# Reordering the narrow attention pipeline: value product before the second scores, projections and statistics further ahead

## What was changed

TensorE's order in a pass becomes: peak transposes, first scores and partners, merged transpose, input transposes of `i + 3`, value product, output projection, second scores and partners, projections of `i + 3`, back transposes. ScalarE's becomes: first exp, merged copy, second exp, `bothT`, heads copy, last two exps, and then key, query and value copies of `i + 3`. VectorE normalises `i + 3` at the head of the pass and takes statistics of `i + 5` (and second statistics of `i + 4`). qT has three buffers in place of two, values and kmask four in place of three, and the passes begin at -5 in place of -3.

```diff
 TensorE (pe_narrow)
-            for i in range(-3, NN + 2):
+            for i in range(-5, NN + 2):
                 if element(i):
                     pe.wait_ge(NS["peaks"], G * (i + 1))
                     pe.wait_ge(NS["both"], min(i + 3, NN))
...
                     nc.tensor.transpose(bank[:, 7, 0:P], merged[n % 2][:, :], ident[:, :]).then_inc(NS["mT_ps"], 1)
+                if element(i + 3):
+                    n = i + 3
+                    pe.wait_ge(NS["normed"], n + 1)
+                    if n:
+                        pe.wait_ge(NS["both"], n)
+                    if cross(n):
+                        nc.tensor.transpose(quarters(4)[:, 1, :], ctx_all[:, n, :], ident[:, :])
+                    nc.tensor.transpose(quarters(4)[:, 0, :], normed[n % 2][:, :], ident[:, :]).then_inc(NS["both_ps"], 1)
                 if element(i - 1):
...
-                if element(i + 2):
-                    n = i + 2
+                if element(i + 1):
+                    scores(i + 1, (0, 1))
+                if element(i):
+                    less_peak(i, (2, 3))
+                if element(i + 3):
+                    n = i + 3
                     pe.wait_ge(NS["both"], n + 1)
...
-                if element(i + 1):
-                    scores(i + 1, (0, 1))
-                if element(i):
-                    less_peak(i, (2, 3))
-                if element(i + 3):
...
                 if element(i - 1):
...
 ScalarE (act_narrow)
                 if element(i):
-                    exps(i, (0, 1))
+                    exps(i, (0,))
                 if element(i - 2):
...
-                if element(i - 1):
...
-                if element(i + 2):
...
                 if element(i):
-                    exps(i, (2, 3))
+                    exps(i, (1,))
                 if element(i + 3):
...
+                if element(i - 1):
...
+                if element(i):
+                    exps(i, (2, 3))
+                if element(i + 3):
...
 VectorE (dve_narrow)
                 if element(i + 3):
                     n = i + 3
+                    if n >= 2:
+                        dve.wait_ge(NS["both_ps"], n - 1)
...
+                if element(i + 5):
+                    n = i + 5
                     if not cross(n):
                         dve.wait_ge(NS["done"], n - NB + 1)
...
-                if element(i + 3) and not cross(i + 3):
-                    n = i + 3
+                if element(i + 4) and not cross(i + 4):
+                    n = i + 4
...
-                if element(i + 3):
...
                 if element(i + 1):
                     peaks(i + 1, (0, 1))
```

More of the change, by code:

```diff
@@ L454, in decoder @@
         bothT = [hb(f"bothT{p}", [P, 2, P]) for p in range(2)]
-        qT = [hb(f"qT{p}", [P, P]) for p in range(2)]
+        qT = [hb(f"qT{p}", [P, P]) for p in range(3)]
         kT = [hb(f"kT{p}", [P, P]) for p in range(2)]
@@ L460, in decoder @@
         peak = [hb(f"peak{p}", [P, H]) for p in range(2)]
-        values = [hb(f"values{p}", [P, H, BAND]) for p in range(3)]
-        kmask = [hb(f"kmask{p}", [P, HG, P]) for p in range(3)]
+        values = [hb(f"values{p}", [P, H, BAND]) for p in range(4)]
+        kmask = [hb(f"kmask{p}", [P, HG, P]) for p in range(4)]
         q_less = [hb(f"q_less{p}", [P, 2, P]) for p in range(2)]
@@ L798, in scores @@
                 for g in groups:
-                    nc.tensor.matmul(bank[:, g % 2, :], qT[n % 2][band(g), :], kmask[n % 3][band(g), :, :],
+                    nc.tensor.matmul(bank[:, g % 2, :], qT[n % 3][band(g), :], kmask[n % 4][band(g), :, :],
                                      start=cross(n), stop=True).then_inc(NS["score_ps"], 1)
@@ L810, in less_peak @@
                     for g in groups:
-                        mm = nc.tensor.matmul(quarters(2 + g % 2)[:, j, :], kmask[n % 3][band(g), j, :],
+                        mm = nc.tensor.matmul(quarters(2 + g % 2)[:, j, :], kmask[n % 4][band(g), j, :],
                                               q_less[n % 2][band(g), j // 2, :], start=True, stop=True)
@@ L833, in pe_narrow @@
                     if n == 0:
-                        pe.wait_ge(NS["cleared"], 8)
+                        pe.wait_ge(NS["cleared"], 10)
                     pe.wait_ge(NS["values"], n + 1)
@@ L839, in pe_narrow @@
                     for h in range(H):
-                        mm = nc.tensor.matmul(quarters(6)[band(h % HG), h // HG, :], values[n % 3][:, h, :],
+                        mm = nc.tensor.matmul(quarters(6)[band(h % HG), h // HG, :], values[n % 4][:, h, :],
                                               probs[n % 2][:, h, :], start=True, stop=True)
@@ L957, in act_narrow @@
                                              bias=cols[:, C_LN1B:C_LN1B + 1]).then_inc(NS["both"], 1)
+                if element(i - 1):
+                    n = i - 1
+                    act.wait_ge(NS["av_ps"], n + 1)
+                    if n >= 2:
+                        act.wait_ge(NS["back_ps"], n - 1)
+                    if cross(n):
+                        nc.scalar.activation(headsT[n % 2][:, :, :], quarters(6), ACT.Identity,
+                                             bias=row_of[:, HD:HD + 1]).then_inc(NS["headsT"], 1)
+                    else:
+                        nc.scalar.activation(headsT[n % 2][:, :, :], quarters(6), ACT.Copy).then_inc(NS["headsT"], 1)
+                if element(i):
+                    exps(i, (2, 3))
+                if element(i + 3):
+                    n = i + 3
+                    act.wait_ge(NS["qkv_ps"], n + 1)
+                    if n >= 4:
+                        act.wait_ge(NS["less_ps"], G * (n - 3))
+                    if n == NB:
+                        act.wait_ge(NS["bias"], 2)
+                    for j in range(HG):
+                        r = PEAK_ROW[j]
+                        bias = row_of[:, r:r + 1] if cross(n) else c0_bias_k[:, j:j + 1]
+                        ins = nc.scalar.activation(kmask[n % 4][:, j, :], bank[:, 5, 0:P], ACT.Identity,
+                                                   scale=head_in[:, j:j + 1], bias=bias)
+                    ins.then_inc(NS["k"], 1)
+                    if n >= 3:
+                        act.wait_ge(NS["less"], n - 2)
+                        act.wait_ge(NS["score_ps"], G * (n - 2))
+                    if cross(n):
+                        nc.scalar.activation(qT[n % 3][:, :], bank[:, 5, P:2 * P], ACT.Copy).then_inc(NS["q"], 1)
+                    else:
+                        nc.scalar.activation(qT[n % 3][:, :], bank[:, 5, P:2 * P], ACT.Identity,
+                                             bias=cols[:, C_BQ:C_BQ + 1]).then_inc(NS["q"], 1)
+                    if n >= 4:
+                        act.wait_ge(NS["av_ps"], n - 3)
+                    nc.scalar.activation(values[n % 4][:, :, 0:HD], bank[:, 5, 2 * P:3 * P].rearrange("p (h d) -> p h d", d=HD),
+                                         ACT.Copy).then_inc(NS["values"], 1)
         def pool_narrow(pool):
@@ L962, in pool_narrow @@
                 nc.gpsimd.memset(peakw[p][:, :], 0.0).then_inc(NS["cleared"], 1)
-            for p in range(3):
+            for p in range(4):
                 nc.gpsimd.memset(values[p][:, :, HD:BAND], 0.0).then_inc(NS["cleared"], 1)
-            pool.wait_ge(NS["cleared"], 5)
-            for p in range(3):
+            pool.wait_ge(NS["cleared"], 6)
+            for p in range(4):
                 nc.gpsimd.memset(values[p][:, :, HD:HD + 1], 1.0).then_inc(NS["cleared"], 1)
@@ L982, in select @@
                                             pattern=[[0, HG], [1, P]], channel_multiplier=-1).then_inc(NS["clean"], 1)
-            for i in range(-3, NN + 2):
-                if element(i + 3):
-                    n = i + 3
-                    inverse_root(n, n + causal_before(n) + 1, moments, rstd, NS["stat"], NS["rstd"], n + 1)
+            for i in range(-5, NN + 2):
+                if element(i + 5):
+                    n = i + 5
+                    inverse_root(n, n + max(0, n - 1 - NB) + 1, moments, rstd, NS["stat"], NS["rstd"], n + 1)
                 if element(i):
                     select(i, (0, 1))
-                if element(i + 3) and not cross(i + 3):
-                    n = i + 3
-                    inverse_root(n, n + causal_before(n) + 2, moments2, rstd2, NS["stat2"], NS["rstd2"], n - NB + 1)
+                if element(i + 4) and not cross(i + 4):
+                    n = i + 4
+                    inverse_root(n, min(n + 2, NN) + causal_before(n) + 1, moments2, rstd2, NS["stat2"], NS["rstd2"], n - NB + 1)
                 if element(i):
@@ L1032, in dve_narrow @@
                     n = i + 3
+                    if n >= 2:
+                        dve.wait_ge(NS["both_ps"], n - 1)
+                    if cross(n):
+                        dve.wait_ge(NS["rstd"], n + 1)
+                        normalise(n, moments, rstd, x[:, n % NB, :], normed[n % 2][:, :]).then_inc(NS["normed"], 1)
```

(11 more changed lines are left out.)

## The program it belongs to

```python
# cross attention on _layernorm(x), context ctx_1024
scores = einsum('bhqd,bhkd->bhqk', qp, kp) / sqrt(HD) * log(b)
scores = scores - max(scores, -1);  causal: -inf above the diagonal
num = exp(scores);  attn = num / (sum(num, -1) + 1.0)
x = x + (attn @ vp) @ Wo.T

# causal attention of the mixture block, on layernorm(_layernorm(x), ln1)
q, k, v = split(nx @ Wqkv + bqkv)
attn = softmax(where(causal, q @ k.T / sqrt(HEAD_DIM), min))
x = x + (attn @ v) @ Wo + bo
```

## Where the time went without the edit

| | |
|---|---|
| time, median of 3 runs | 1042.55 us (1042.17 to 1044.07) |
| profiled execution, its own time | 1038.91 us |
| its span | 1037.2 us |
| TensorE matmul, weight load | 766.9 us (74%), 636.1 us (61%) |
| VectorE, ScalarE, GpSimd | 566.7 us (55%), 518.9 us (50%), 413.3 us (40%) |

### Its profile

How to read it: one execution, slowest core, us unless ns; L and a number is a source line. 1 busy time by engine, 2 the same in 40 slices (tenths; PEclk the granted TensorE clock), 3 DMA queues, 4 the chain that set the end, 5 groups by cost and what they waited for, 6 DMA issues and landing times.

```text
span 1037.2 us, 20991 instructions
## 1 busy us (share of the span) xinstructions
PE 766.9 (74%) x7085; PEld 636.1 (61%) x7085; DVE 566.7 (55%) x1586; ACT 518.9 (50%) x1357; POOL 413.3 (40%) x603
## 2 busy tenths in 40 slices
PE   4656888888888867439974768999999984049950
PEld 3544666666666646239972547888888873049950
DVE  4864455556555546006645766766677766016545
ACT  2433555555555533327852436666666653026642
POOL 3372333344444431764541212333333231764543
PEclk9966889889999985659995989999999995569985
DMA  6104000000000003323121000000000004132122
GB/s 184 41 1 201 1 2 2 2 2 3 2 1 2 2 1 103 112 73 94 37 62 51 1 8 7 6 7 6 5 5 3 1 19 150 54 88 76 37 86 62
DMA packets 42401, 41.36 MB, mean 40 GB/s; under 512 B 4502, under 2 KB 36844, under 8 KB 42060
## 3 DMA queue, kind: packets, MB, share of 16 engines
q1 hardware_dynamic: 36908, 25.44, 8.3%
q0 software_dynamic: 4544, 9.38, 2.7%
q10 hardware_dynamic: 864, 5.45, 1.3%
HBM read 24.65 MB, written 15.61 MB: 39 GB/s over the span
## 4 chain that ended last, share of the span: by engine, by line
PE 54%; ACT 13%; issue 12%; DVE 11%; POOL 6%; DMA 3%; SPq 0%; DVEq 0%; POOLq 0%; ACTq 0%
PE bank L1703 7%; PE bank L1713 7%; PE bank L1353 6%; ACT probs L898 4%; PE bank L799 3%; ACT kmask L930 3%; PE bank L1336 3%; PE bank L811 3%; POOL slots_in L1843 3%; PE bank L1370 3%; PE bank L1323 2%; PE bank L1310 2%; PE bank L840 1%; DVE probs L1499 1%; PE bank L821 1%
## 5 line engine op out<-in xcount | busy, mean ns | idle before, releaser
L981 POOL TENSOR_SCALAR_AFFINE_SELECT probs<-probs 128x512 f32<-128x512 f32 x128 | 78.3, 635 | 157.6 <-ACT probs L898 157.6
L1473 POOL TENSOR_TENSOR probs<-probs,den 128x512 f32<-128x512 f32 x64 | 65.7, 1040 | 147.3 <-DVE den L1510 147.3
L1023 DVE TENSOR_REDUCE peakw<-bank 128x4 f32<-128x512 f32 x128 | 82.5, 686 | 62.1 <-PE bank L799 61.1
L898 ACT ACTIVATE probs<-bank 128x512 f32<-128x512 f32 x128 | 70.3, 611 | 83.8 <-PE bank L811 83.8
L1856 POOL DMA_INDIRECT slots_out<-tile_y,tile_rows x78 | 78.0, 1000 | 81.7 <-DVE tile_y L2054 78.8
L1813 ACT ACTIVATE hidden<-bank,w 128x128 f32<-128x128 f32 x312 | 89.0, 369 | 39.9 <-DVE w L2048 37.0
L2041 DVE COPY w<-experts 128x512 f32 x78 | 33.5, 430 | 116.2 <-PE bank L1703 76.8
L1703 PE MATMUL bank<-tileT,w 128*128 128x128 f32 x624 | 86.3, 284 | 0.5 <-ACT tileT L1805 0.5
L1713 PE MATMUL bank<-w,hidden 128*128 128x128 f32 x624 | 83.1, 278 | 0.0
L1843 POOL DMA_INDIRECT slots_in<-m_rows,slot x64 | 61.9, 967 | 50.9 <-DVE slot L2003 32.0
L1703 PEld LDWEIGHTS bank<-tileT,w 128*128 128x128 f32 x624 | 79.1, 199 | 2.6 <-issue 1.3
(11 more groups left out here) (344 smaller groups left out, 1885.4 us busy)
## 6 DMA issues: line engine op xcount, KB each, us to landing
slots_in<-spare ACTq DMA_DIRECT2D x2, 2535.0 KB, 12.3
tile_rows<-slots_in SPq DMA_DIRECT2D x8, 520.0 KB
w_rows<-in_L_ffn_fc_w SPq DMA_DIRECT2D x16, 256.0 KB, 3.3
pairs<-slots_out SPq DMA_DIRECT2D x16, 256.0 KB, 3.2
experts<-in_L_ffn_W SPq DMA_DIRECT2D x16, 256.0 KB, 5.5
slots_out<-tile_y,tile_rows POOLq DMA_INDIRECT x78
slots_in<-m_rows,slot POOLq DMA_INDIRECT x64, 2.3
ctx_rows<-in_ctx SPq DMA_DIRECT2D x16, 64.0 KB, 1.8
```

Source lines behind the costliest of these rows:

```text
L898: nc.scalar.activation(probs[n % 2][:, HG * g:HG * g + HG, :], quarters(2 + g % 2), ACT.Exp, scale=scale).then_inc(NS["probs"], 1)
L981: nc.gpsimd.affine_select(out=pr, in_=pr, compare_op=ALU.is_ge, fill=0.0, base=0, pattern=[[0, HG], [1, P]], channel_multiplier=-1).then_i ...
L1023: nc.vector.tensor_reduce(spread[:, :, g, 0:2], quarters(g % 2).rearrange("p (v j) k -> p v j k", v=2), AX.X, ALU.max).then_inc(NS["peaks" ...
L1473: nc.gpsimd.tensor_tensor(probs[p1][:, hs, :], probs[p1][:, hs, :], den[p1][:, hs].unsqueeze(2).to_broadcast([P, HG, P]), ALU.mult).then_i ...
```

## Measured

New time over old: 0.9536, so faster.

The changed kernel takes 996.25 us (median of 4 runs, 991.87 to 999.23) against 1043.31 us for the kernel before on the same chip: ratio 0.9536, 95% interval 0.9505 to 0.9568. The profiled execution took 995.37 us, its span is 993.6 us, 43.6 us less than before.

The account below looks back on a forecast made before the run. TensorE was taken as the busiest engine of the narrow pipeline, held up by late bothT copies for 36.2 of 274 us; 1042.55 - 36.2 + 3 (longer fill) + 3 (new short waits) = 1012 us, range 998 to 1030.

Parts of the forecast that it names:

- The wait for the copy: Head of each narrow-pipeline pass: TensorE's waits for bothT, 36.2 us in 29 waits, 1.25 us each, would go.
- The peaks under TensorE's remaining work: End of each pass: VectorE's 1.29 us of peaks would lie under second partners, projections and back transposes on TensorE.
- up to 36.2 us of 274 go: 31 narrow-pipeline passes, 274 us: only order and buffers change, so at most the 36.2 us of bothT waits go.
- new short waits: In the passes, around the exps above all: an estimated 3 us return as new waits.
- longer fill: Ahead of the first scores: one more projection and its copies cost about 3 us.
- The fear: Key, query, value copies delay the next first exp: a pass loses 2.1, gains 1.25 us; 1069 us; slower 0.07.

## Afterwards

### Why the prediction was half right

The forecast was faster, 1012 us with a range of 998 to 1030; the kernel took 996.25 us. The direction and the wait that was to go held; that the wait also lowered TensorE's clock was missing. The gain of 47 us is half as large again as the 30.5 us forecast.

**The main cause: the idle ahead of the peak transposes, and the clock that this idle cost.** In the kernel before, TensorE stood still for 36.2 us ahead of the peak transposes, because ScalarE copied the transposed input (bothT) last in each pass. In the changed kernel TensorE's idle in the stage falls from 39.3 to 3.0 us (36.3 us), and its busy time falls from 234.7 to 219.3 us (15.4 us) for the same matmuls, as the granted clock of the stage rises from 0.93 to 1.00. Two runs tie the clock to the idle. With one wait put into the changed kernel, so that TensorE again stood 38.8 us at that place, the clock fell to 0.91, the busy time rose by 18.1 us and the kernel took 1048.42 us. With four useless matmuls per pass in the idle of the kernel before, the clock rose to 1.00, the stage became 13.8 us shorter and that kernel 12.7 us faster (1030.86 us). So the clock accounts for 11 to 14 us: 11.0 us is the fall in busy time in the cross attention, where the clock rose, and 13.8 us is what the useless matmuls brought. The other 4.4 us of the 15.4 lie in the causal attention, whose clock was 1.00 before and after; their cause stays open.

**The wait for the copy: right, and rightly sized.** The forecast took 36.2 us of waits to go, and the idle fell by 36.3 us. Moving that copy alone ahead of the last two exps in the kernel before brought 28 us (1015.53 us). In that run the stage's idle fell by only 15.6 us, as 19.0 us of waits for the peaks took the place of the old ones in 31 passes; the rest came from 15.3 us less busy time.

**The peaks under TensorE's remaining work: right.** The forecast had VectorE's 1.29 us of peaks, the row maxima that the transposes read, covered by the work put behind the second scores. With the projections put back ahead of those scores, ScalarE's key, query and value copies put back ahead of its last two exps, and the rest of the change kept, the peaks showed again as 24.3 us of waits, and the kernel took 1024.05 us. So the earlier copy alone does not bring the whole gain; the place of the projections and their copies is needed too. The value product, which the title names, already stood ahead of the second scores in the kernel before: of TensorE's order only the input transposes (now ahead of the value product) and the projections moved. No run took back the earlier statistics or the added buffers alone, so their share is not shown.

**What failed: "No work is removed, only order and buffers. So up to 36.2 us of 274 go."** With these words the forecast made the idle the upper bound of the gain. It took TensorE's busy time as fixed, and it was not: in the trace before, the value products of two neighbouring passes of the cross attention, the same work, took 1.08 us at a granted clock of 1.00 and 1.94 us at 0.50:

```profile
128.45 1.08 PE L840 MATMUL bank<-probs,values 128*32 128x128 f32 x32
136.91 1.94 PE L840 MATMUL bank<-probs,values 128*32 128x128 f32 x32
```

The missing term is 15.4 us of busy time, 11 to 14 us of it the clock. With it the sum is 1012 - 15.4 = 996.6 us, next to the 996.25 us measured, but that this fits so well is luck: the 3 us forecast for new waits did not come, 5.1 us were lost behind the stage, and the two traced executions differ by 43.5 us where the medians differ by 47.1 us. The clock row of the page before, with its 8s in the cross half, had said that there was something to win there.

**The small terms.** Three microseconds were given back for new short waits; the whole idle left is 3.0 us, where 39.3 - 36.2 = 3.1 us lay outside the wait for the copy before, so none were added. Three were given for a longer fill, and the first peak transposes do start 3.0 us later (103.0 against 100.0). But they start at 102.2 us in the kernel with the copy alone moved, whose fill is the old one, so this is no measure of the fill. From the last peak transposes to the end of the program the six kernels traced take 662.8 to 668.6 us; the 5.1 us lost there lie within that spread, and no cause is claimed for them.

**The fear did not come true.** The strongest way to a slower kernel was that the key, query and value copies would hold up the next first exp. In the changed trace that exp follows the partners: ScalarE has been idle for 0.81 us when they come in the pass shown, and over the stage it stands 66.7 us, in 62 waits, ahead of its exps until the partners come. So the copies are done in time.

### What to carry to other kernels

An idle gap on TensorE that comes back every pass can cost more than its length. If the granted clock of that stage is below 1.00, or the same matmuls show two durations, add to the expected gain what the busy time would shrink by at full clock; useless matmuls put into the gap tell whether the clock follows it. When one engine's in-order queue closes the loop, first move the copy that the others wait for ahead of the work that nobody waits for yet, and then put independent work behind the step that becomes the next wait.

### What the runs showed of the hardware

The clock fell with gaps that were short. In the kernel before, TensorE stood still for at most 1.9 us at a time for that copy, 1.36 us in most passes of the cross half of the stage (100 to 242 us), and that half was granted 0.87 of 2.4 GHz (0.90 from 120 us on): part of it ran at 1.2 GHz. With the copy alone moved, so that the gap was 0.52 to 0.63 us in nearly all passes, the stage was granted 0.99; with the gap filled, 1.00. The Trainium skill, page "TensorE: Matmul & The Clock Gate", section "What's actually happening", says that "the default state is throttled, and activity releases the throttle"; these runs agree, since useless matmuls alone raised the clock of the stage from 0.93 to 1.00.

A gap of the same length did not always lower the clock. In the causal half (242 to 374 us before), with gaps of 1.09 us in passes of 9.14 us it kept 1.00 in the kernel before; with gaps of 1.10 us in passes of 9.00 us, in the changed kernel with the stall put in, it was granted 0.96, and three of its passes took 10.55 us. What makes the difference stays open.
